# A transformer tower on one core: LoRA fetches moved ahead of the experts, norm tile and final tiles shifted, ScalarE tables touched early

**Trace summary.** The page is one execution under the profiler, slowest core; times in us unless marked ns, Lnnn a source line. Parts: engine busy times, 40 slices in busy tenths (PEclk is TensorE's granted clock), DMA queues, the critical chain, the costliest instruction groups (busy, mean ns, idle before and its releaser), DMA issues.

```text
span 2999.8 us, 60798 instructions
## 1 busy us (share of the span) xinstructions
PE 2736.2 (91%) x18414; PEld 1986.9 (66%) x18414; DVE 1604.4 (53%) x3002; ACT 1106.1 (37%) x2141; POOL 1372.2 (46%) x1058
## 2 busy tenths in 40 slices
PE   5999999998799999999879999999988899999997
PEld 5876556694787556568477756557857775665874
DVE  4466777251646676715264666762426466775242
ACT  2213555414221455532421145553232124555233
POOL 4233555626333355553633245564362335556345
PEclk9999999999999999999999999999999999999999
DMA  4143121247524222125642322212673432121367
GB/s 149 65 136 91 48 49 41 72 145 234 177 85 132 77 56 54 28 86 169 218 163 96 120 69 55 54 35 92 187 224 125 125 109 66 47 49 42 99 198 234
DMA packets 195654, 322.71 MB, mean 108 GB/s; under 512 B 20624, under 2 KB 104592, under 8 KB 194896
## 3 DMA queue, kind: packets, MB, share of 16 engines
q1 hardware_dynamic: 172560, 245.49, 27.5%
q0 software_dynamic: 22848, 74.21, 7.9%
HBM read 209.51 MB, written 110.10 MB: 107 GB/s over the span
## 4 chain that ended last, share of the span: by engine, by line
PE 71%; DVE 8%; issue 8%; POOL 4%; DMA 4%; ACT 3%; DVEq 0%; SPq 0%; POOLq 0%; ACTq 0%
PE ps L1320 12%; PE ps L1173 10%; PE ps L1233 10%; PE ps L1192 10%; PE ps L1252 10%; PE ps L1261 5%; PE ps L1350 3%; PE ps L1157 3%; PE ps L1363 3%; PE ps L1197 2%; PE ps L1105 2%; DVE work L951 2%; PE ps L1126 1%; ACT work L748 1%; POOL attn L550 1%
## 5 line engine op out<-in xcount | busy, mean ns | idle before, releaser
L965 DVE TENSOR_REDUCE mx<-ps 128x1 f32<-128x512 f32 (+3 forms) x1216 | 740.9, 653 | 407.1 <-PE ps L1197 265.2
L748 ACT ACTIVATE work<-ps 128x512 f32<-128x512 f32 (+3 forms) x1536 | 656.8, 496 | 606.0 <-PE ps L1233 516.4
L1233 PE MATMUL ps<-ring,kst 98*128 98x512 f32 (+3 forms) x1536 | 526.5, 385 | 24.4 <-ACT work L748 21.7
L1192 PE MATMUL ps<-kst,ring 96*128 96x512 f32 (+3 forms) x1536 | 497.5, 372 | 27.0 <-DMA kst<-qk_dram 16.7
L1173 PE MATMUL ps<-x_hi,ring 128*128 128x512 f32 x1280 | 410.0, 402 | 22.3 <-POOL attn L550 22.3
L1233 PEld LDWEIGHTS ps<-ring,kst 98*128 98x128 f32 x1536 | 276.3, 191 | 168.6 <-ACT work L748 96.7
L1192 PEld LDWEIGHTS ps<-kst,ring 96*128 96x128 f32 x1536 | 279.1, 192 | 129.7 <-issue 55.1
L567 POOL TENSOR_SCALAR_AFFINE_SELECT work<-work 128x512 f32<-128x512 f32 x256 | 162.0, 634 | 435.9 <-ACT work L748 435.9
L1252 PE MATMUL ps<-work,vg 128*32 128x512 f32 (+3 forms) x3072 | 307.4, 519 | 38.5 <-DVE attn L995 21.7
L577 POOL TENSOR_TENSOR trig<-trig,work 128x1024 f32<-128x1024 f32 x128 | 301.9, 2378 | 14.6 <-ACT work L748 14.6
L1320 PE MATMUL ps<-ring,x_hi 128*128 128x256 f32 x1536 | 284.8, 285 | 2.5 <-DVE h L1037 2.5
(11 more groups left out here) (127 smaller groups left out, 4128.0 us busy)
## 6 DMA issues: line engine op xcount, KB each, us to landing
raw<-chunks_dram SPq DMA_DIRECT2D x118, 512.0 KB, 4.0
ring<-qk_dram SPq DMA_DIRECT2D x192, 256.0 KB, 4.2
qk_dram<-r_hi SPq DMA_DIRECT2D x80, 256.0 KB, 2.0
qk_dram<-attn SPq DMA_DIRECT2D x80, 256.0 KB, 2.4
y_dram<-x_hi SPq DMA_DIRECT2D x32, 512.0 KB, 3.6
y_dram<-x_lo SPq DMA_DIRECT2D x32, 512.0 KB, 6.0
x_hi<-z_dram SPq DMA_DIRECT2D x16, 1024.0 KB, 7.8
out_dram<-h SPq DMA_DIRECT2D x32, 512.0 KB, 5.4
```

What stands on the lines that cost most here:

```text
L748: act.activation(work[:, n % 3, j, 0:w], ps[:, S_BANKS[(GQ * n + j) % 3], 0:w], ACT.Exp, scale=SCALE).then_inc(e_set, 1)
L965: v.tensor_reduce(out=mx[:, 1 - u, j:j + heads, qt, kh], in_=bank[:, 0:heads * w].rearrange("p (j n) -> p j n", j=heads), axis=AX_X, op=AL ...
L1192: last = mm_(bank[:, w * j:w * j + w], ring[0:96, 4 * (1 - u) + j0 + j, P * qt:P * qt + P], kst[0:96, 1 - u, H * kh:H * kh + w], start=Tru ...
L1233: mm_(ps[:, S_BANKS[(GQ * n + j) % 3], 0:w], kst[0:98, u, P * kt:P * kt + P], ring[0:98, 4 * u + j, q0:q0 + w], start=True, stop=True).the ...
```

**Old kernel.**

| What | Value |
|---|---|
| median of three runs | 3005.4 us (3004.19 to 3010.08) |
| profiled execution, its own time | 3001.59 us |
| its span in the profile | 2999.8 us |
| TensorE matmuls busy | 2736.2 us (91%) |
| VectorE, ScalarE, GpSimd busy | 1604.4, 1106.1, 1372.2 us |
| TensorE idle until a Gelu of ScalarE (L801) ended, before `up` (L1350) | 49.3 us in 12 waits, the longest 8.2 us |
| GpSimd idle until a store of normalised tiles ended, before its index copy (L634) | 191.2 us in 4 waits, the longest 47.9 us |
| one indirect DMA instruction on GpSimd (LoRA rows, L521) | 0.95 us, with 0.30 us of idle before it |
| VectorE subtraction of norm tile 6 ahead of the mean of tile 7 | at 673.05 us, 1.23 us |
| stretch 571.4 to 676.0 us (output projection): TensorE busy, granted clock | 100.87 us, 1.00 |
| stretch 676 to 740 us (experts) | 60.23 us, 0.95 |
| stretch 740 to 800 us (last step, final tiles, next embedding) | 39.61 us, 0.86 |

**Reference program.**

```python
def tok(x, masks):                       # embedding with three LoRA tables of rank 128
    result = weight[x]
    for A, Bm, m in ((A_cl, B_cl, m1), (A_lm, B_lm, m0), (A_prime, B_prime, m0)):
        result = result + 2.0 * (A[x * m] @ Bm)
    return result

h = tok(x, masks)
h = h + attention(layernorm(h))          # 32 query heads, 8 key heads, rotary, causal
t = layernorm(h)[:, perm].reshape(-1, 16, 64)
t = gelu(einsum('bhd,hdm->bhm', t, up))  # up: 16 x 64 x 256
t = einsum('bhm,hmd->bhd', t, down)      # down: 16 x 256 x 64
h = h + t.reshape(-1, 1024)[:, unperm]
```

**Patch.**

- GpSimd copies the token indices and fetches the first four tiles' LoRA rows of the next batch before it waits for the stored normalised tiles, during the output projection, and no longer at expert steps 8 to 11.
- For the last norm tile, VectorE computes mean and variance before the low half of tile 6. The tile is turned (TensorE), and its halves are written (ScalarE, VectorE), at expert step 2 in place of step 1; on ScalarE this now comes behind the Gelu of its step.
- Final tiles 0 and 1 are turned at steps 14 and 15, and the other six behind the stage; before, tiles 0 to 2 were turned at steps 13 to 15. The stores' order follows.
- ScalarE runs a one-element Sqrt, Exp and Gelu ahead of the stages that use these functions, and its wait for the output projection stands behind the first step's Gelu.

```diff
@@ -183,6 +183,7 @@
         rstd = sb("rstd", [P, T])
         nwt = sb("nwt", [P, T])
         mx = sb("mx", [P, 2, GQ, T, 2])
+        warm = sb("warm", [1, 4])
         negm = sb("negm", [P, 2, 2, MROWS])
         m_hi = sb("m_hi", [MROWS, 2, P], F32R)
         m_lo = sb("m_lo", [MROWS, 2, P], F32R)
@@ -314,6 +315,7 @@
         f_ps = sem("f_ps")
         f_set = sem("f_set")
         stored = [sem(f"stored{x}") for x in range(4)]
+        warmed = sem("warmed")
         gate_pool = sem("gate_pool")
         gate_act = sem("gate_act")
         gate_dve = sem("gate_dve")
@@ -467,12 +469,12 @@
                 z_cols(0)
                 for c in range(2, 4):
                     load_chunk(b + 1, c, c % 2)
-                for t in range(3):
+                for t in range(2):
                     store_rows(t)
                 for c in range(4, C_M):
                     load_chunk(b + 1, c, c % 2)
                 z_cols(1)
-                for t in range(3, T):
+                for t in range(2, T):
                     store_rows(t)
             for x in range(4):
                 sp.wait_ge(stored[x], 32 * (B + 1))
@@ -629,10 +631,12 @@
                     pool.indirect_dma_start(f32(gathered_in(hf, hh)), None, y_dram[hf],
                                             bass.IndirectOffsetOnAxis(ap=pu[:, hh:hh + 1], axis=0)).then_inc(t_in[8 * hf + PAIRS[8 * hf:].index(hh // 2)], 16)
 
-                gate(y_out[0], (b + 1) * 128)
                 pool.wait_ge(pu_set, 1)
                 pool.tensor_copy(idx_now[:], idx_all[:, :, bass.ds((b + 1) * T, T)]).then_inc(idx_cp, 1)
                 gate(idx_cp, b + 2)
+                for t in range(4):
+                    lora_rows(t)
+                gate(y_out[0], (b + 1) * 128)
                 for x in range(2):
                     for hh in range(8 * x, 8 * x + 8):
                         gather(0, hh)
@@ -646,8 +650,6 @@
                         for pp1 in PAIRS[8 + 2 * (st - 3):10 + 2 * (st - 3)]:
                             for hh in (2 * pp1, 2 * pp1 + 1):
                                 gather(1, hh)
-                    if 8 <= st < 12:
-                        lora_rows(st - 8)
                     for c in {11: (0,), 13: (1,), 14: (2,), 15: (3,)}.get(st, ()):
                         first_lo(b + 1, c)
                     gate(dn_set, b * NST + st + 1 + 4)
@@ -664,6 +666,7 @@
             act.sem_inc(v_set, 4)
             act.sem_inc(e_set, 3)
             act.sem_inc(gel_set, 2)
+            act.sem_inc(warmed, 1)
 
             def gate(s, value):
                 act.wait_ge(s, value)
@@ -692,6 +695,12 @@
                 gate(at_ps, b * T + t + 1)
                 act.activation(a_t[t % 2][:, 0, :], ps[:, t % 2, 0:3 * R], ACT.Copy).then_inc(at_hi, 1)
 
+            def table(func, k):
+
+                gate(warmed, k + 1)
+                act.activation(warm[:, 0:1], ones[0:1, 0:1], func).then_inc(warmed, 1)
+
+            act.wait_ge(consts, 7)
             for c in range(C_V):
                 first_hi(0, c)
             for t in range(2):
@@ -702,6 +711,7 @@
             with act.Fori(0, B) as b:
 
                 ln = b * 2
+                table(ACT.Sqrt, b * 3)
                 for t in range(1, T):
                     if 1 < t + 1 < T:
                         lora_hi(b, t + 1)
@@ -717,6 +727,8 @@
                     if t in V_TURNS:
                         stream_hi(ln, V_TURNS[t], 6)
                 first_hi(b, C_M + 1)
+
+                table(ACT.Exp, b * 3 + 1)
 
                 def rotated_hi(m, hf):
                     gate(p_add, (b * MT + m) * 2 + hf + 1)
@@ -786,21 +798,23 @@
                     if t >= 1:
                         stream_hi(ln, t - 1, 4 + 2 * ((t - 1) % 2))
                     root(ln, t)
-                gate(op_ps, (b + 1) * NOUT)
+                table(ACT.Gelu, b * 3 + 2)
                 for st in range(NST):
 
                     for c, done in {11: ((0, 10),), 13: ((1, 12),), 14: ((2, 14),), 15: ((3, 14),)}.get(st, ()):
                         gate(up_ps, (b * NST + done) * 2)
                         first_hi(b + 1, c)
-                    if st == 1:
-                        stream_hi(ln, T - 1, 4 + 2 * ((T - 1) % 2))
                     for e in range(2):
                         act.wait_ge(up_ps, (b * NST + st) * 2 + e + 1)
                         if st >= 2 and e == 0:
                             act.wait_ge(dn_ps, b * NST + st - 1)
                         act.activation(gel[2 * (st % 2) + e], ps[:, 2 * e:2 * e + 2, :], ACT.Gelu).then_inc(gel_set, 1)
+                    if st == 0:
+                        gate(op_ps, (b + 1) * NOUT)
                     if st < 2:
                         wide_hi(C_U + 2 + st)
+                    if st == 2:
+                        stream_hi(ln, T - 1, 4 + 2 * ((T - 1) % 2))
                 for t in range(2):
                     lora_hi(b + 1, t)
                 gate(up_ps, (b + 1) * (2 * FH))
@@ -1040,10 +1054,10 @@
 
                     tile_stats(ln, t, 0)
                     tile_stats(ln, t, 1)
+                    tile_mean(ln, t)
+                    tile_var(ln, t)
                     if t == T - 1:
                         stream_lo(ln, t - 1, 4 + 2 * ((t - 1) % 2))
-                    tile_mean(ln, t)
-                    tile_var(ln, t)
                     for step in range(4):
                         newton(ln, t, step)
                     normalise(ln, t, y[:, t % 2, :])
@@ -1072,13 +1086,13 @@
                         layernorm_tile(b * 2 + 1, t)
                 for st in range(NST):
                     downward_out(st)
-                    if st == 0:
+                    if st == 1:
                         stream_lo(b * 2 + 1, T - 1, 4 + 2 * ((T - 1) % 2))
-                    if 12 <= st < 15:
-                        add_final(st - 12)
+                    if 13 <= st < 15:
+                        add_final(st - 13)
                     if st >= 14:
                         lora_lo(b + 1, st - 14)
-                for t in range(3, T):
+                for t in range(2, T):
                     add_final(t)
 
 
@@ -1379,10 +1393,10 @@
                     up(st)
                     if st:
                         downward(st - 1)
-                    if st == 1:
+                    if st == 2:
                         turn_stream(b * 2 + 1, T - 1, 4 + 2 * ((T - 1) % 2), 2, y[:, (T - 1) % 2, :])
-                    if st >= 13:
-                        final(st - 13)
+                    if st >= 14:
+                        final(st - 14)
 
                 pe.wait_ge(gel_set, (b + 1) * (2 * FH) + 1)
                 turn_rows(b + 1, 0)
```

**Estimate beforehand.** Where the change acts, TensorE was taken to follow ScalarE. Per batch, 8 us, 3.5 us, 2.5 us and 0.5 us less 3 us gave 11.5 us, 46 us in all: 2959 us, range 2943 to 2981 us.

**After the run.** The edit saved 1.0% of the run time.

The kernel after the change takes 2974.45 us (median of 4, 2970.91 to 2976.42) against 3004.8 us (median of 4) before, run on the same chip. The ratio is 0.9895, with a 95% interval of 0.9883 to 0.9907: 30 us faster, about 7.6 us in each of four batches. The profiled execution took 2976.42 us, its span 2974.6 us. The time lies in the range that was given; the gain is two thirds of the 46 us forecast.

What follows compares the result with a forecast made beforehand.

Steps and rivals of the forecast that it cites:

- its largest term: Experts' end: LoRA fetches moved off steps 8 to 11 bring chunk 2 some 8 us earlier; 8 us in each batch.
- the norm tile's part: Experts' start: the mean ahead of the 1.23 us subtraction and the turn one step later take 3.5 us off.
- the table loads: Head of the next batch: two table loads of 1.28 us each leave the chain, 2.5 us.
- the gap before the last step would close: TensorE's 6.17 us gap before the last expert step closes as chunk 2 arrives earlier; within the 8 us term.
- the slow matmuls behind it: Eight matmuls behind the 6.17 us gap took 3.78 us against 2.11 us mid-stage; this loss closes too, within the 8 us.
- 0.5 us for Exp: The small early Exp activation gives perhaps 0.5 us in each batch.
- The charge for GpSimd's pace: TensorE runs ahead of GpSimd; step 6's scatter at 721.78 holds up a copy of step 10: 3 us taken back.
- its worst case: Expert stage: gains become scatter waits, two more final tiles stand behind it; 3015 us; slower overall given 0.03.

**Why the prediction was right in direction and too large in size.**

**What caused the gain.** GpSimd issued eight LoRA fetches, 1.26 us each, between the scatters of expert steps 8 to 11. Everything that ends the stage hangs on GpSimd there: the scatters that free the copy buffers, and the low half of weight chunk 0, which lets chunk 2 be loaded, which ScalarE takes in order before the Gelu of step 14. Before this stage GpSimd had up to 47.9 us of idle time. With the fetches moved there and nothing else changed, the kernel took 2977.2 us against 3008.0 us, ratio 0.9896, where the whole change has 0.9895: 31 us alone, as much as the whole change's 30. The forecast named this as its largest term, 8 us in each batch, and alone it is 7.7 us.

**The other parts cancel.** The last norm tile's part alone, its mean computed ahead of a subtraction and its turn one step later, gives 8 us (ratio 0.9965), the small activations that load tables early give none (0.9995, 0.9985 to 1.0005), and the move of the final tiles costs 12 us: with the whole change but the final tiles at steps 13 to 15 as before, the kernel took 2962.1 us, against 2974.5 us. The parts are not independent, so these figures, two taken from the kernel before and one from the kernel after, are no sum. Put in one after the other they read: the fetches alone, 0.9896; with the norm tile's part and the table loads, 0.9851, about 14 us more; with the move of the final tiles, 0.9895, about 13 us back.

**Where the forecast failed: the gap before the last step would close.** It said that chunk 2 would come some 8 us earlier, so that the 6.17 us gap closes and the slow matmuls behind it with it. Chunk 2 came 10.6 us earlier (733.58 against 744.13 us), but TensorE reached the gap 8.4 us earlier as well (its last transposes ahead of it at 730.28 against 738.67 us), and gaps of 4.0, 3.9, 5.0 and 4.0 us stayed. The forecast had measured both against the old schedule and added 8 and 3.5 us as if they didn't meet. Alone, with the start as late as before, the moved fetches did close the gap, to 0.3 to 0.8 us. Two things made the step miss. The chunk's load, issued at 724.77 us right behind the loads of the scattered columns (720.82 us), took 8.70 us in place of 3.96 us, so 15.3 us won on GpSimd became 10.6 us on ScalarE. That the loads ahead of it are the cause is argued from the moved traffic (381 GB/s in those 8.70 us against 233 GB/s in the 3.96 us before); no run issued the loads in another order. And the clock fell behind all four of these gaps: in the 13 us with the last step the granted clock was 0.74, the level of 1.2 GHz for part of it, and `up` and `downward` of the last step took 3.78 and 3.09 us against 2.10 and 1.94 us with the clock at 1.00. So middle and end of the stage shrank by 2.8 us in each batch and not by 8.

**The gap is a matter of ScalarE's order.** With the high halves of chunks 2 and 3 put behind the Gelus of steps 14 and 15, and chunk 2 arriving no earlier (736.19 us), the kernel took 2946.2 us, ratio 0.9794. The end of the stage fell from 19.2 to 12.4 us in each batch, and nothing took it back.

**The start of the stage.** The forecast took 3.5 us for the norm tile's part; the start shrank by 4.5 us in each batch. One of the two gaps went, the other fell from 3.71 to 2.63 us. Of the 4.5 us some hang on the clock: where it fell behind the 2.63 us gap, in two of four batches, the start took 23.6 us, and 22.0 us in the others, against 27.0 to 27.9 us before. With the norm tile's part alone, what the start won was mostly waited for again: with the LoRA fetches still in place the copy of step 12 started at 734.99 us, where it had been at 735.79 us before, after a wait of 8.44 us for a scatter. Where the Gelus don't wait for chunk 2, the same part is worth 23 us (2969.2 us without it against 2946.2 us with it), of which 4.8 us in each batch lie in the stage.

**The table loads.** This term of the sum failed as well. The forecast had 2.5 us at the head of each next batch and 0.5 us for Exp. Of the two loads of 1.28 us one shortened a wait of TensorE by its full length (3.23 to 1.95 us), yet alone the part gave nothing that can be measured (3006.7 against 3008.0 us). The Exp load had stood in a wait for the first scores already, and the Gelu one was not hidden: it still stands between the last Sqrt and the first Gelu, in front of which ScalarE waits only 0.8 us, and the extra activation came with waits longer by 0.06 and 0.29 us at the two gaps there.

**The charge for GpSimd's pace.** The forecast took back 3 us in each batch for a copy of step 10, held up near 720 us by the scatter of step 6. The copy did wait, until 720.07 us, but TensorE runs two copies ahead and never noticed: the middle of the stage is 35.28 us in each batch, the same as in every run with the fetches moved. The charge fell elsewhere: at chunk 2, and at the final tiles, whose move the forecast had priced only in its worst case, and there as two more tiles behind the stage where it is one (six in place of five). A final tile at step 13 waits 1.0 to 2.4 us for its columns, but inside a wait that comes anyway, and it leaves less of it in one piece: in the first batch waits and slow matmuls cost 4.1 us with it and 6.8 us without.

**What to carry to other kernels.**

When a wait is taken out, work out both times again, when the data arrive and when the reader does: an earlier reader meets the next fixed arrival. An engine that works in order should not take an input that may be late in front of work that others wait for; putting two copies of each batch behind the Gelus gave 28 us here, nearly as much as the whole change. If TensorE must wait, a small piece of work inside the wait can be worth more than its own time: 1.1 us of transposes put into a wait saved 2.7 us in the first batch, as the waits grew shorter and less of the work behind them ran at the slow clock. And a change of several parts is to be measured part by part, since here one part cost 12 us inside a gain of 30.

**What the runs showed of the hardware.**

The same load of 512 KB landed 3.96 us after its issue in one schedule and 8.70 us after it in another, where two loads of 1 MB had been issued 4 us ahead of it. The page "DMA: Bandwidth & Descriptors" of the Trainium skill, section "Issuing engines are not separate DMA queues", says that transfers started by ScalarE, SyncE or GpSimd run on the same 16 DMA engines and interleave. The trace agrees: while the load was under way for 8.70 us, SyncE's column loads and GpSimd's scatters were as well, and the 16 engines moved 381 GB/s at a busy share of about 1; in the 3.96 us before the change they moved 233 GB/s at a busy share of 0.75.

A gap of 4.01 us on TensorE was followed by eight matmuls in 3.78 us, 1.8 times the usual 2.1 us, one of 0.44 us by eight in 2.13 us. In between, the length of a gap does not tell what follows. Gaps of 2.63 us were followed by 2.12 us in some batches and by 2.77 to 3.06 us in others. In the kernel before, a gap of 3.71 us was followed by 3.78 us in the first batch and by 2.13 us, full speed, in the second, where the next gap, of 2.11 us, was followed by 2.71 us:

```profile
1418.26 2.13 PE L1350 MATMUL ps<-x_lo,ring 128*128 128x512 f32 x8 [3.71 <-ACT work L801]
...
1425.40 2.71 PE L1350 MATMUL ps<-x_lo,ring 128*128 128x512 f32 x8 [2.11 <-ACT work L801]
```

A table load took 1.28 us with nothing visible around it, in ScalarE's timeline of the kernel after:

```profile
671.91 0.20 ACT L688 ACTIVATE sd<-ve 128x1 f32<-128x1 f32 x1 [0.76 <-DVE ve L873]
672.13 1.28 ACT L701 ACT_TABLE_LOAD   x1
673.43 0.20 ACT L701 ACTIVATE warm<-ones 1x1 f32<-1x1 f32 x1
```

The page "ScalarE: Activation LUTs" of the Trainium skill, section "What ACT_TABLE_LOAD costs", gives about 1283 ns for the load, which agrees, and about 1380 ns of drain on top. Here the load begins 0.02 us behind the Sqrt and the next activation 0.02 us behind the load, so the switch cost 1.3 us; the measurement decides.
